# Gate and up in Strassen's seven products, and the output projection's first chunks in the last head's steps

## The diff under test

- Gate and up: for each pair of row blocks of a weight (256 features) Strassen's seven products replace the eight block products: the inner dimension is cut in two halves of 16 tiles, the columns in two halves of 512. Each product is 16 matmuls of 128x512. Products 6 and 7 are accumulated onto the banks of 1 and 4. VectorE makes five sums of weight blocks for each pair and six sums of result blocks; five sums of input halves are made once. ScalarE copies three of the products out of PSUM.
- Weights come in pairs into three buffers. Blocks 0 to 83 of h are stored to memory and read back by 84 transfers, as the input halves and buffers are given up; the down projection's first four chunks take each piece of h four times in turn, in 11 pieces instead of 10.
- The output projection's first chunk is spread over the last head's steps, its second goes over the last division; the last tile of each waits for that division. The third chunk's weights are loaded early.

```diff
--- before.py
+++ after.py
...
+def products():
+    for k in range(NM):
+        yield k, 2
+        if k:
+            yield k - 1, 7
+        for m in (5, 1, 3, 6, 4):
+            yield k, m
+    yield NM - 1, 7
+M_DONE = {km: n + 1 for n, km in enumerate(products())}
+STARTS = {2: 0, 5: 1, 1: 2, 3: 3, 4: 4}
+SUM_NO = {2: 1, 5: 2, 1: 3, 6: 4, 7: 5}
+def m_bank(k, m):
+    return (5 * k + STARTS[{6: 1, 7: 4}.get(m, m)]) % 8
+PIECES = [range(0, 8), range(8, 14), range(14, 20), range(20, 28), range(28, 36), range(36, 44),
+          range(44, 52), range(52, 60), range(60, 68), range(68, 76), range(76, 86)]
...
+        xnv = xn_own.rearrange("p (c b n t) -> p c b n t", c=2, n=2, t=512)
+        B = [[xnv[:, c, :, n, :] for n in range(2)] for c in range(2)]
+        XS = {1: R3[:, 0:8192].rearrange("p (b t) -> p b t", t=512),
+             6: R3[:, 8192:16384].rearrange("p (b t) -> p b t", t=512),
+             7: R2[:, 0:8192].rearrange("p (b t) -> p b t", t=512),
+             3: B[0][1], 4: B[1][0], 2: B[0][0], 5: B[1][1]}
...
+        def w_sum(k, m):
+            if m == 3:
+                return w_block(k, 0, 0)
+            if m == 4:
+                return w_block(k, 1, 1)
+            if m == 6:
+                return w_block(k, 1, 0)
+            if m == 7:
+                return w_block(k, 0, 1)
+            if k == 0 and m == 2:
+                return R3[:, 16384:18432]
+            at = 16384 + ((k % 2) * 3 + {2: 0, 5: 1, 1: 2}[m]) * 2048
+            return R2[:, at:at + 2048]
...
+        FILL_LAST = [0, 4, 8, 8, 4, 4, 8, 5, 5, 5, 5, 6]
...
+            for k in range(2, NM):
+                if k >= 3:
+                    eng.wait_ge(S["pe_m"], M_DONE[k - 3, 7])
+                w = wuL if k % 2 else wgL
+                eng.dma_start(wraw[k % 3][1], w[k // 2 * 2 + 1, :, :]).then_inc(wss[k % 3], 16)
+                eng.dma_start(wraw[k % 3][0], w[k // 2 * 2, :, :]).then_inc(wfs[k % 3], 16)
...
+            for p in range(NM // 2 - 1):
+                eng.wait_ge(S["dv_h"], 2 * p + 1)
+                eng.dma_start(h_hbm[2 * p + 1, :, :], hbuf[1]).then_inc(h_out[1], 16)
+                eng.wait_ge(S["dv_h"], 2 * p + 2)
+                eng.dma_start(h_hbm[2 * p, :, :], hbuf[0]).then_inc(h_out[0], 16)
+            free = {0: (NM - 3, 7), 1: (NM - 2, 1), 2: (NM - 1, 1), 3: (NM - 1, 1), 4: (NM - 1, 3), 5: (NM - 1, 3),
+                    6: (NM - 1, 6), 7: (NM - 1, 4), 8: (NM - 1, 4), 9: (NM - 1, 7), 10: (NM - 1, 7)}
+            for e, blocks in enumerate(PIECES):
+                eng.wait_ge(S["pe_m"], M_DONE[free[e]])
+                last = min(blocks[-1], 83)
+                eng.wait_ge(h_out[0], 16 * (last // 2 + 1))
+                eng.wait_ge(h_out[1], 16 * ((last + 1) // 2))
+                if e == 10:
+                    eng.wait_ge(S["dv_h"], NM)
+                for i in blocks:
+                    if i < 84:
+                        eng.dma_start(h_place(i), h_hbm[i, :, :]).then_inc(h_in[e], 16)
...
+            def o_proj(hc, k):
+                d, half = k // 2, k % 2
+                b = hc % 2
...
+                w = wo_third if hc == 2 else wqb[b]
+                mm = eng.matmul(bank(b * 2 + half), w[:, d * 128:(d + 1) * 128],
+                                ctxT[:, d * 1024 + half * 512:d * 1024 + (half + 1) * 512],
+                                start=(d == 0), stop=(d == DC - 1))
+                if k == 63:
+                    mm.then_inc(S["pe_o"], 1)
...
+                if h + 1 == NH:
+                    for k in range(sum(FILL_LAST[:n % 12]), sum(FILL_LAST[:n % 12 + 1])):
+                        o_proj(0, k)
...
-            eng.wait_ge(S["dv_ctx"], 4 * NH)
-            eng.wait_ge(S["ac_exp"], 12 * NH)
-            for hc in range(DC):
...
-                for d in range(DC):
-                    for half in range(2):
-                        mm = eng.matmul(bank(b * 2 + half), wqb[b][:, d * 128:(d + 1) * 128],
-                                        ctxT[:, d * 1024 + half * 512:d * 1024 + (half + 1) * 512],
-                                        start=(d == 0), stop=(d == DC - 1))
-                mm.then_inc(S["pe_o"], 1)
...
+            for k in range(62):
+                o_proj(1, k)
+            for hc in range(2):
+                for k in (62, 63):
+                    o_proj(hc, k)
+            for hc in range(2, DC):
+                for k in range(64):
+                    o_proj(hc, k)
+            for k, m in products():
+                eng.wait_ge(S["dv_s"], 5 * k + SUM_NO.get(m, 3))
+                if k == 0 and m in (1, 3, 4, 6, 7):
+                    eng.wait_ge(S["dv_t"], {1: 1, 6: 2, 3: 3, 7: 4, 4: 5}[m])
+                n = 5 * k + STARTS.get(m, 0) - 8
+                if m == 6:
+                    eng.wait_ge(S["ac_e"], 3 * k + 3)
+                elif m == 7:
+                    eng.wait_ge(S["dv_c"], 6 * k + 5)
+                elif n < 0:
+                    eng.wait_ge(S["ac_oev"], DC)
+                elif n % 5 < 2:
+                    eng.wait_ge(S["ac_e"], 3 * (n // 5) + n % 5 + 1)
                 else:
-                    eng.wait_ge(S["ac_g"], i - 1)
-                for d in range(DC):
-                    for half in range(2):
-                        mm = eng.matmul(bank(b * 2 + half), wgb[b][:, d * 128:(d + 1) * 128],
-                                        xn_own[:, d * 1024 + half * 512:d * 1024 + (half + 1) * 512],
-                                        start=(d == 0), stop=(d == DC - 1))
-                mm.then_inc(S["pe_g"], 1)
-                eng.wait_ge(wus[b], 16 * (i // 2 + 1))
-                if i >= 2:
-                    eng.wait_ge(S["dv_h"], i - 1)
-                for d in range(DC):
-                    for half in range(2):
-                        mm = eng.matmul(bank(4 + b * 2 + half), wub[b][:, d * 128:(d + 1) * 128],
-                                        xn_own[:, d * 1024 + half * 512:d * 1024 + (half + 1) * 512],
-                                        start=(d == 0), stop=(d == DC - 1))
-                mm.then_inc(S["pe_u"], 1)
+                    eng.wait_ge(S["dv_c"], 6 * (n // 5) + {2: 4, 3: 2, 4: 6}[n % 5])
+                for d in range(16):
+                    mm = eng.matmul(bank(m_bank(k, m)), w_sum(k, m)[:, d * 128:(d + 1) * 128], XS[m][:, d, :],
+                                    start=(d == 0 and m not in (6, 7)), stop=(d == 15),
+                                    skip_group_check=m in (6, 7))
+                mm.then_inc(S["pe_m"], 1)
...
+            def take(k, m):
+                eng.wait_ge(S["pe_m"], M_DONE[k, m])
+                if k:
+                    eng.wait_ge(S["dv_c"], 6 * (k - 1) + {2: 5, 5: 3, 1: 3}[m])
+                eng.activation(eM[m], bank(m_bank(k, m)), AF.Copy).then_inc(S["ac_e"], 1)
...
+                eng.activation(hbuf[r], c2 if r else c1, AF.Silu, scale=sgT_t[:, i:i + 1]).then_inc(S["ac_g"], 1)
+            for k in range(NM):
+                if k % 2:
+                    silu(k // 2, 1)
+                take(k, 2)
+                if k % 2:
+                    silu(k // 2, 0)
+                take(k, 5)
+                take(k, 1)
...
+            def w_add(k, m):
+                sem = S["dv_s"]
+                if m == 2:
+                    eng.wait_ge(wss[k % 3], 16 * (k // 3 + 1))
+                    if k >= 2:
+                        eng.wait_ge(S["pe_m"], M_DONE[k - 2, 1])
+                if m == 5:
+                    eng.wait_ge(wfs[k % 3], 16 * (k // 3 + 1))
+                if m in (6, 7):
+                    eng.wait_ge(sem, 5 * k + 3)
+                if m == 2:
+                    eng.tensor_add(w_sum(k, 2), w_block(k, 1, 0), w_block(k, 1, 1)).then_inc(sem, 1)
+                elif m == 5:
+                    eng.tensor_add(w_sum(k, 5), w_block(k, 0, 0), w_block(k, 0, 1)).then_inc(sem, 1)
+                elif m == 1:
+                    eng.tensor_add(w_sum(k, 1), w_block(k, 0, 0), w_block(k, 1, 1)).then_inc(sem, 1)
+                elif m == 6:
+                    eng.tensor_sub(w_sum(k, 6), w_block(k, 1, 0), w_block(k, 0, 0)).then_inc(sem, 1)
+                else:
+                    eng.tensor_sub(w_sum(k, 7), w_block(k, 0, 1), w_block(k, 1, 1)).then_inc(sem, 1)
+            def last_blocks(k):
+                sem, at = S["dv_c"], 6 * k
+                p = k // 2
+                eng.wait_ge(S["pe_m"], M_DONE[k, 4])
+                eng.tensor_add(c21, bank(m_bank(k, 4)), eM[2]).then_inc(sem, 1)
+                if k % 2:
+                    eng.wait_ge(sem, at + 5)
+                    eng.wait_ge(S["ac_g"], 2 * p + 1)
+                    eng.scalar_tensor_tensor(hbuf[1], c2, suT_t[:, 2 * p + 1:2 * p + 2], hbuf[1],
+                                             ALU.mult, ALU.mult).then_inc(S["dv_h"], 1)
+                eng.wait_ge(S["pe_m"], M_DONE[k, 7])
+                eng.tensor_add(c11, bank(m_bank(k, 7)), c11).then_inc(sem, 1)
+                if k % 2:
```

(166 more changed lines are left out.)

47 lines of the change are left out of this document (11 added, 36 removed), and 3 rows, old and new, of the table SEM_NAMES.

## The program it belongs to

```python
xn = layernorm(x)
q, k, v = rope(xn @ Wq), rope(xn @ Wk), xn @ Wv           # split into heads of 128
s = softmax(causal(q @ k.T / sqrt(128))) @ v
s = s.reshape(b, t, 4096) @ Wo
g = silu((xn @ w_gate.T) * s_gate)
u = (xn @ w_up.T) * s_up
ffn = ((g * u) @ w_down.T) * s_down
out = x + s * silu(ffn)
```

## Where the time went without the edit

| | |
|---|---|
| time, median of 2 runs | 5793.64 us (5520.29 to 6066.99) |
| profiled execution, its own time | 5437.78 us |
| its span, slowest core (2) | 5436.2 us |
| spans of cores 0, 1, 2, 3 | 5408.6, 5408.1, 5436.2, 5436.1 us |
| spans of cores 4, 5, 6, 7 | 5408.1, 5408.3, 5408.1, 5410.6 us |
| granted TensorE clock, core 2 / core 1 | 0.991 / 0.997 |
| busy: TensorE, VectorE, ScalarE | 98%, 16%, 11% of the span |
| chain that ended last | TensorE 97% |

### Its profile

How to read it: one execution, slowest core, us unless ns; L and a number is a source line. 1 busy time by engine, 2 the same in 40 slices (tenths; PEclk the granted TensorE clock), 3 DMA queues, 4 the chain that set the end, 5 groups by cost and what they waited for, 6 DMA issues and landing times.

```text
span 5436.2 us, 58952 instructions; the slowest of 8 cores (5408.1 to 5436.2 us)
## 1 busy us (share of the span) xinstructions
PE 5347.9 (98%) x25600; PEld 2475.0 (46%) x25600; DVE 869.6 (16%) x1142; ACT 623.2 (11%) x792; POOL 319.2 (6%) x608
## 2 busy tenths in 40 slices
PE   5999999999999999999999999999999999999999
PEld 3444455555344444444444444444444444444444
DVE  6412455555100000000000000000000010000000
ACT  3200344444100000000000000000000000000000
POOL 1000000000000000000000000000000111111111
PEclk8999999999899999999999999999999999999999
DMA  8533332232355655555555455555455676666665
GB/s 144 81 58 56 59 61 48 47 62 40 56 88 97 103 83 86 85 86 88 87 80 76 76 76 78 78 77 75 76 76 77 139 135 109 112 115 109 112 116 88
DMA packets 167324, 460.71 MB, mean 85 GB/s; under 512 B 63520, under 2 KB 63648, under 8 KB 134816
## 3 DMA queue, kind: packets, MB, share of 16 engines
q0 software_dynamic: 86976, 371.23, 46.4%
q1 hardware_dynamic: 80096, 85.71, 5.1%
HBM read 786.14 MB, written 41.94 MB: 152 GB/s over the span
## 4 chain that ended last, share of the span: by engine, by line
PE 97%; DVE 1%; DMA 1%; ACT 1%; issue 0%; DVEq 0%; POOL 0%; ACTq 0%; POOLq 0%
PE PS L546 22%; PE PS L526 22%; PE PS L517 22%; PE PS L503 9%; PE PS L432 8%; PE PS L414 7%; PE PS L470 2%; PE PS L450 2%; PE PS L472 2%; DVE stats L637 1%; DMA R<-x_seq 1%; ACT R L565 0%; PE PS L397 0%; DVE R L647 0%; DVE R L714 0%
## 5 line engine op out<-in xcount | busy, mean ns | idle before, releaser
L526 PE MATMUL PS<-R,WB 128*128 128x512 bf16 x5504 | 1202.0, 379 | 0.0
L517 PE MATMUL PS<-R,WB 128*128 128x512 bf16 x5504 | 1202.0, 379 | 0.0
L546 PE MATMUL PS<-R,WB 128*128 128x512 bf16 x5504 | 1188.1, 379 | 0.0
L526 PEld LDWEIGHTS PS<-R,WB 128*128 128x128 bf16 x5504 | 538.6, 98 | 649.3
L546 PEld LDWEIGHTS PS<-R,WB 128*128 128x128 bf16 x5504 | 538.6, 98 | 649.4
L517 PEld LDWEIGHTS PS<-R,WB 128*128 128x128 bf16 x5504 | 538.5, 98 | 649.5
L738 DVE SCALAR_TENSOR_TENSOR R<-PS,suT_t,R 128x1024 bf16<-128x1024 f32 x86 | 110.4, 1284 | 2739.3 <-PE PS L526 2739.3
L432 PE MATMUL PS<-R,WB 128*128 128x512 bf16 x1984 | 488.9, 379 | 0.0
L503 PE MATMUL PS<-R,WB 128*128 128x512 bf16 x2048 | 472.0, 397 | 5.9 <-DVE R L716 5.9
L414 PE MATMUL PS<-R,WB 128*128 128x512 bf16 x2048 | 451.7, 381 | 5.4 <-ACT R L565 5.4
L596 ACT ACTIVATE R<-PS 128x1024 bf16<-128x1024 f32 (+3 forms) x384 | 311.5, 811 | 442.2 <-PE PS L450 442.2
(11 more groups left out here) (55 smaller groups left out, 1329.3 us busy)
## 6 DMA issues: line engine op xcount, KB each, us to landing
WB<-wuL POOLq DMA_DIRECT2D x86, 1024.0 KB, 10.3
WB<-wgL POOLq DMA_DIRECT2D x86, 1024.0 KB, 10.1
WB<-wdL POOLq DMA_DIRECT2D x192, 288.0 KB, 4.4
WB<-woL POOLq DMA_DIRECT2D x32, 1024.0 KB, 10.5
WB<-wdL POOLq DMA_DIRECT2D x128, 256.0 KB, 5.1
WB<-wqL POOLq DMA_DIRECT2D x31, 1024.0 KB, 10.2
R<-x_seq POOLq DMA_DIRECT2D x32, 512.0 KB, 10.1
WB<-x_ownT SPq DMA_DIRECT2D x32, 512.0 KB, 4.9
```

Of the source, the lines that this page charges most:

```text
L517: mm = eng.matmul(bank(b * 2 + half), wgb[b][:, d * 128:(d + 1) * 128], xn_own[:, d * 1024 + half * 512:d * 1024 + (half + 1) * 512], star ...
L526: mm = eng.matmul(bank(4 + b * 2 + half), wub[b][:, d * 128:(d + 1) * 128], xn_own[:, d * 1024 + half * 512:d * 1024 + (half + 1) * 512], ...
L546: mm = eng.matmul(bank(DOWN_BANK[hc % 4] + half), wdb[n % WD_SLOTS][:, k * 128:(k + 1) * 128], h_read(i)[:, half * 512:(half + 1) * 512], ...
```

## Measured

The edit saved 5.9% of the run time.

| | before | after |
|---|---|---|
| time, median of all runs (same session) | 6028.95 us (10 runs) | 5387.26 us (13 runs) |
| lowest | 5434.43 us | 5106.79 us |
| ratio after to before | | 0.9411, interval 0.937 to 0.9451 |
| core 5 of the profiled executions | 5408.3 us | 5101.1 us |

The account below looks back on a forecast made before the run. The prediction took TensorE, busy for 98% of the span, to bound the kernel. It summed 5438 - 297 (matmuls) - 25 (gaps and clock) + 15 (waits) = 5131 us, said 5150 for more clock loss, range 5085 to 5380.

Parts of the forecast that it names:

- 1,376 matmuls fewer, 297 us, all on the path: Gate and up: seven Strassen products make 9,632 matmuls instead of 11,008, removing 297 us, all on the path.
- 10 us of gaps around the last division: Around the last division: output projection chunks one and two fill TensorE's gaps, counted as 10 us saved.
- Some 15 of the 30 us that the low clock cost behind the pause: Around the last division: filling gaps recovers about 15 of 30 us lost at clock 0.81; the stretch may come elsewhere.
- VectorE's 14 us in each 24.2 us are hidden: Gate and up: VectorE's weight sums, block sums and scaled product take about 14 us per 112 matmuls (24.2 us), hidden.
- The strongest way to the other side: Gate and up: late VectorE sums or semaphores add about 4 us in each of 86, 344 us, giving 5475; slower: 0.04.
- 10 us of waiting at the down projection's start, 5 us at the first products: Down projection's start and first products: 10 us and 5 us of waiting added, as nearly all h returns from memory.
- the estimate of over 200 GB/s: Down projection's start: 19 MB of h besides 11 MB of weights within 148 us, over 200 GB/s.
- 138 GB/s at a share of 0.66: Rate of the earlier stretch that loaded 8 MB, set against the over 200 GB/s expected at the down projection's start.
- 19 MB: Down projection's start: amount of h expected back from memory within 148 us, besides 11 MB of weights.
- The time: 5150 us, 5085 to 5380: Whole kernel: 5131 us raised to 5150 for a little more clock loss; range's upper part for a lower granted clock.
- starting term of 5438 us: Whole kernel: the time before the change from which the savings were subtracted and the waits added.
- The sum of 5131 us: Whole kernel: 5438 - 297 - 25 + 15 = 5131 us, before the allowance for more clock loss.

## Looking back

### Why the direction and the size were right and the time lay above the range

The main cause of the measured gain is the number of matmuls. Gate and up went from 11,008 to 9,632, and on a core at full clock the stage from 2375.9 to 2080.0 us, 295.9 of the 307.2 us that the core gained. With one product of 16 matmuls computed twice in each pair of weight blocks, everything else as in the change, the stage took 2377.0 us again.

The prediction's steps, one by one:

- **1,376 matmuls fewer, 297 us, all on the path.** Right. The stage gained 295.9 us, and the eighth product put back cost 297.0. TensorE had no waits in the stage before, and had 2.2 us of them after.
- **10 us of gaps around the last division.** Right: the stage of gate and up began 11.2 us earlier, and TensorE's idle time from 1340 to 1400 us fell from 11.4 to 1.1 us. With only this part of the change the kernel took 0.9973 of the time before (0.9962 to 0.9984), 12 us on a core at full clock. This is the change's smaller part.
- **Some 15 of the 30 us that the low clock cost behind the pause.** Not borne out. In the profile before, cores 2 and 3 had a granted clock of 0.82 from 1400 to 1560 us, and cores 0, 1 and 4 to 7 had the same pause and did not. With Strassen's products alone the pause was back on all eight cores of the profiled execution, and from 1400 to 1560 us each of them had a clock of 0.99 or 1.00. With the pause taken away alone, cores 0 to 3 still ended 20 to 30 us behind the others. So the pause alone does not bring the low stretch, a late pair or die comes without it too, and no trace supports a share booked as a gain. On the slowest core the fall from some 5436 to 5107 to 5126 us is 2 to 22 us more than the 307.2 us of a core at full clock, so the 15 us lie near what was measured, but by luck as far as these runs show. Whether the change makes such stretches rarer stays open: after it there are executions in which every core ends within 7 us of the others (5106.8 us), and such in which one pair or one die ends some 15 to 25 us late (5123.0 and 5126.5 us).
- **VectorE's 14 us in each 24.2 us are hidden.** Right, and it was less: 218.3 us of 480 are 11.0 us in each 24.2. The Trainium skill, VectorE: DVE Perf Modes, "The perf-mode tier table", gives 1224 ns for a two-tensor operation on 2,048 bf16 columns held in the core's memory; the trace agrees with 1.22 us, where the prediction had allowed 1.7. The strongest way to the other side, late sums in every product, was refuted twice: by TensorE's waits, and by a kernel whose weight sums were doubled. VectorE then was busy for 334.8 of 480 us, and TensorE kept its 2225 matmuls in 480 us. Core 5 lost 14.6 us: 7.7 as one wait in the first pair, some 5 by a lower clock behind that wait, and 1.8 ahead of the stage.
- **10 us of waiting at the down projection's start, 5 us at the first products.** Too much: no wait for h or weights ahead of the down projection's matmuls, 1195.0 us against 1195.1 for all from there to the end, and 1.3 us at the first product (0.9 more at the last). The rate was near the estimate of over 200 GB/s: 194 GB/s at a DMA share of 0.90 over the 148 us of the first four chunks, and 245 GB/s at 1.04 from 3940 to 3990 us, with TensorE busy throughout. What failed is the conclusion that such a rate brings waits. It came from setting the estimate against 138 GB/s at a share of 0.66, which is a mean over two unlike parts of the trace before: on core 2, 51 GB/s from 4180 to 4241 us, before any of h was read back, and 228 GB/s at a share of 0.99 from 4241 to 4300 us, with TensorE busy for all 59 us (the rows below). The trace in hand thus showed over 200 GB/s without a wait. The amount of h was also taken too low, at 19 MB: 84 blocks of 256 KB are 22 MB. Part of it moved early, as the first pieces are issued from 3863 us on, 43 us before the stage, and from 3865 to 3906 us the engines already moved 203 GB/s at a share of 0.71.

```profile
core 2: us, PE busy (x) PEld busy (x) DVE busy (x) ACT busy (x) POOL busy (x), PEclk, DMA share, GB/s
4180.00:4241.00 61.00, 61.00 (x285) 27.65 (x283) 2.57 (x2) 2.23 (x2) 3.71 (x7) 1.00 0.35 51
4241.00:4300.00 59.00, 59.00 (x275) 26.76 (x274) 1.28 (x1) 0.00 (x0) 7.92 (x15) 1.00 0.99 228
```

- **The time: 5150 us, 5085 to 5380.** This is the step that failed, by its starting term of 5438 us and by the room that the range left for a lower clock. The sum of 5131 us stands 24 us above the 5107 us of the executions in which all cores kept their clock, much of it the 15 us of waits; the forecast ratio, 5150 / 5438 = 0.947, lies close to, and a little above, the measured 0.9411 (0.937 to 0.9451). But the measured median of all runs is 5387.26 us, 7 us over the range. The prediction built on the profiled execution of before, at a clock of 0.991, and gave the low clock only the upper part of the range. Yet the median time of before that was in hand stood at 5793.64 us, 356 above that profile. And the median run of after had a clock of about 0.941 on cores 4 to 7, where they took 5374.2 to 5385.6 us, beside 5099.0 to 5104.4 on cores 0 to 3. Scaled by the measured 0.9411, as an estimate, the known 5793.64 us would have been 5452, and the 5520.29 us 5195; a range up to about 5500 at least was what the table before asked for. The 13 executions after lay between 5106.8 and 5976.9 us, so where their median fell is in part chance, and what sets the low clock in one execution and not in the next stays open.

How the clock makes such a time is seen on core 0 of the profiled execution after, in the same 480 us of gate and up in which core 5 did 2226 matmuls:

```profile
core 0: us, PE busy (x) PEld busy (x) DVE busy (x) ACT busy (x) POOL busy (x), PEclk, DMA share, GB/s
2240.00:2720.00 480.00, 476.81 (x1794) 198.84 (x1829) 178.71 (x196) 47.64 (x65) 16.93 (x32) 0.81 0.45 80
```

TensorE is as busy as ever, at 0.81 of its clock, and 1829 weight loads (one for each matmul) pass instead of 2224. The Trainium skill, TensorE: Matmul & The Clock Gate, Part 1, tells of a limit on peak current that takes a whole die to 13/16 of the clock (81.2%) once three of its cores run dense matmuls, and holds it while the load lasts. The level agrees with the 0.81. Dense matmuls on three cores did not always bring it here: cores 4 to 7 kept 1.00 in the same 480 us. That it takes the whole die does not agree with every stretch either: cores 0 and 1 stood at 0.81 while cores 2 and 3 had a mean of 0.88, and before, from 1460 to 1560 us, cores 2 and 3 stood at 0.81 beside cores 0 and 1 at 1.00.

### What to carry to other kernels

When TensorE is busy for 98% and its waits add up to some microseconds, price a change by its matmuls at the pace of the stage itself (480 us / 2226), and give the work that moves to another engine only a check that it fits. Here 112 matmuls leave 24.2 us for VectorE's 11. Take the level of the time from the timed runs and not from the one profiled execution: if those two lie 6.5% apart, the range must reach from one to the other. Before a transfer rate is priced as a wait, split the stretch that it is compared with where the transfers begin: a mean of 138 GB/s hid 228. A low clock that is seen behind a pause on two of eight cores can't be booked as the pause's cost, as long as six cores have the pause without it.

### What the runs showed of the hardware

- On the chip on which the kernels with parts of the change ran, one die lost clock where DMA and TensorE worked hardest together. With Strassen's products alone, from 3950 to 4000 us at the down projection's start, with the DMA engines' share at 1.04, core 3 had a granted clock of 0.89 (210 matmuls in 50 us). Core 5, on the other die, kept 1.00 with the same share (233 in 50 us). Neither core's TensorE waited there. The loss did not end with the transfers' peak: from 4100 to 5000 us, at shares of 0.63 to 0.65, core 3 had 0.97 to 0.98. Whether the transfers cause it was not tried; the same die also ended some 13 to 36 us late with the kernel before, which reads back less.
- In the profiled execution after the change cores 0 and 1 had the same clock and so had cores 2 and 3, but not the two pairs (0.81 and 0.88 in the same stretch). It is no rule: with one product computed twice, cores 0 and 1 had mean clocks of 0.961 and 0.946 in one execution.
- A wait of TensorE can cost more than its length. With the weight sums doubled, a wait of 7.7 us on core 5 was followed by 16 matmuls in 5.8 us instead of 3.45 and by 39 matmuls in 10 us instead of 48, at a granted clock of 0.81, some 5 us in all. Cores 6 and 7 had 1.00 in those 10 us.
- Eighty-four transfers of 256 KB for h, 14.9 us each from issue to landing in the median, were hidden as well as four of 2 MB had been at 42.7 us: many small pieces, in the order in which they are needed, can begin as soon as each place is free.
